# Attention beside a mixture of experts: stacked queries, keys and row maxima copied between on-chip tiles, and another order of the first loads and splits

## What was changed

The two DRAM tensors go. The columns of the query and key weights are put in another order on the host, so that a head's 16 rows lie on every fourth of 64 partitions and a copy from `stg` to `QS` or `KS` needs no pass through DRAM. The row maxima are copied from `mTs` directly. The staging of a batch waits for the copies of the batch before, and its place among the slots moves from 2 and 3 to 10 and 13. In the first stretch the shared weights are loaded ahead of the biases, GpSimd's memsets of `V` and `KS` wait for the layer norms, ScalarE splits the shared weights later, and VectorE computes their low part in GpSimd's place.

```diff
-        kind, b = {2: ("q", b + 3), 3: ("k", b + 3), 7: ("onT", b - 1), ...
+        kind, b = {10: ("q", b + 3), 13: ("k", b + 3), 7: ("onT", b - 1), ...
+    QK_MOVES = 16 * 12
+    def qk_moved(b):
+        return QK_MOVES * (b // 3 + 1) + (32 if b % 3 == 2 else 0)
...
-        sp.dma_start(bq[:, :], bqk).then_inc(b_in, 16)
+        sp.dma_start(raw[:, O_SGU:O_SD]..., wsgu).then_inc(w_in0, 16)
+        sp.dma_start(raw[0:SH, O_SD:NST]..., wsd).then_inc(w_in0, 16)
+        sp.dma_start(raw[:, O_WO:O_SGU]..., wo).then_inc(w_in0, 16)
         sp.dma_start(bv[:, :], ...)
         sp.dma_start(bo[:, :], ...)
-        (wo, wsgu, wsd)
+        sp.dma_start(bq[:, :], bqk).then_inc(b_in, 16)
...
-        def qk_write(b):
-            for w, (s0, ready) in enumerate(((0, stg_q), (2, stg_k))):
-                sp.wait_ge(ready, b + 1)
-                for s in (s0, s0 + 1):
-                    sp.dma_start(qk_d[b, s].rearrange("(k p) q -> p k q", p=P), raw32(stg[s][:, :, :]))\
-                      .then_inc(qk_w, 16)
-        def qk_read(b):
+        def qk_move(b):
             s = b % 3
-            sp.wait_ge(qk_w, 64 * (b + 1))
...
             if b >= 3:
                 sp.wait_ge(st_full, H * (b - 2))
-            for par in range(2):
-                for dst, parts in ((QS[s], (0, 1, 0)), (KS[s], (2, 2, 3))):
-                    for r, part in enumerate(parts):
-                        src = qk_d[b, part].rearrange("(k r d) q -> r d k q", r=2, d=HD)[par]
-                        lo = 64 * par + HD * r
-                        sp.dma_start(raw32(dst[lo:lo + HD, :, :]), src).then_inc(qk_in[s], 16)
+            for dst, parts, ready in ((QS[s], (0, 1, 0), stg_q), (KS[s], (2, 2, 3), stg_k)):
+                sp.wait_ge(ready, b + 1)
+                for par in range(2):
+                    for r, part in enumerate(parts):
+                        lo = 64 * par + HD * r
+                        sp.dma_start(raw32(dst[lo:lo + HD, :, :]),
+                                     raw32(stg[part][64 * par:64 * par + 64, :, :]))\
+                          .then_inc(qk_in[s], 16)
...
         def m_move(b):
             sp.wait_ge(m_ok, b + 1)
-            sp.dma_start(m_d[b], raw32(mTs[:, :])).then_inc(m_w, 16)
-            sp.wait_ge(m_w, 16 * (b + 1))
             for par in range(2):
-                src = m_d[b].rearrange("(k r) q -> r k q", r=2)[par:par + 1]
+                src = raw32(mTs[par:H:2, :])
...
+        pool.wait_ge(xn_ok, TILES)
         link(pool.memset(V[:, :, :, :, HD:32], 0.0))
...
-        link(pool.tensor_tensor(WSL[:, O_WO:O_SD], raw[:, O_WO:O_SD], raw32(WSH[:, O_WO:O_SD]),
-                                ALU.subtract))          # GpSimd; and the same for O_SD:NST
...
-        sc.wait_ge(w_in0, 48)                           # ScalarE, was behind xt_high(1)
+        sc.wait_ge(w_in0, 48)                           # now behind xt_high(7)
         nc.scalar.activation(WSH[:, O_WO:O_SD], raw[:, O_WO:O_SD], ACT.Copy)
         nc.scalar.activation(WSH[0:SH, O_SD:NST], raw[0:SH, O_SD:NST], ACT.Copy).then_inc(wsh_ok, 1)
...
-        logits(0)
         logits_t(2)
         logits_t(3)
+        logits(0)
...
-                sc.wait_ge(qk_w, 64 * b)
+                sc.wait_ge(qk_in[(b - 1) % 3], qk_moved(b - 1))
...
+        ve.wait_ge(wsh_ok, 2)                           # VectorE, behind xt_low(7)
+        low(WSL[:, O_WO:O_SD], raw[:, O_WO:O_SD], WSH[:, O_WO:O_SD])
+        low(WSL[0:SH, O_SD:NST], raw[0:SH, O_SD:NST], WSH[0:SH, O_SD:NST]).then_inc(wsl2_ok, 1)
...
-                ve.wait_ge(m_w, 16 * b)                 # VectorE, neg_max(b)
+                ve.wait_ge(m_in[(b - 1) % 3], 32 * ((b - 1) // 3 + 1))
...
+    head = np.arange(16).reshape(4, 2, 2).transpose(1, 2, 0)     # host: order of the weights' columns
+    order = (head[:, :, None, :] * 16 + np.arange(16)[None, None, :, None]).reshape(-1)
```

More of the change, by code:

```diff
@@ L63, in block_kernel @@
     xs_d = nc.dram_tensor("slot_rows", [REG + OVT * P, ROW], f32, kind="Internal").ap()
-    qk_d = nc.dram_tensor("qk_parts", [B, 4, 2 * P, SEQ], f32, kind="Internal").ap()
-    m_d = nc.dram_tensor("neg_max", [B, H, SEQ], f32, kind="Internal").ap()
     CHAINS = 2
@@ L223, in block_kernel @@
     sat_hi, sat_ok = sem("shared_actT_hi"), sem("shared_actT_ok")
-    stg_q, stg_k, qk_w = sem("q_staged"), sem("k_staged"), sem("qk_written")
+    stg_q, stg_k = sem("q_staged"), sem("k_staged")
     qk_in = [sem(f"qk_in{s}") for s in range(3)]
@@ L228, in block_kernel @@
     pv_ok, ot_ok, norm_ok = sem("pv_ok"), sem("ot_ok"), sem("norm_ok")
-    v_ok, m_ok, m_w = sem("v_ok"), sem("m_ok"), sem("m_written")
+    v_ok, m_ok = sem("v_ok"), sem("m_ok")
     ont_ok, base_ok, out_w = sem("onT_ok"), sem("base_ok"), sem("out_written")
@@ L252, in extra @@
         b, s = divmod(n, H)
-        kind, b = {2: ("q", b + 3), 3: ("k", b + 3), 7: ("onT", b - 1), 9: ("mT", b + 1), 11: ("o", b - 1),
+        kind, b = {10: ("q", b + 3), 13: ("k", b + 3), 7: ("onT", b - 1), 9: ("mT", b + 1), 11: ("o", b - 1),
                    14: ("v", b + 1)}.get(s, (None, 0))
@@ L349, in _ @@
             sp.dma_start(base[:, 4 * g:4 * g + 4, :], x_v[:, 4 * g:4 * g + 4, :]).then_inc(x_in[g], 16)
-        sp.dma_start(bq[:, :], bqk).then_inc(b_in, 16)
+        sp.dma_start(raw[:, O_SGU:O_SD].rearrange("p (c n) -> p c n", c=DC), wsgu).then_inc(w_in0, 16)
+        sp.dma_start(raw[0:SH, O_SD:NST].rearrange("p (c n) -> p c n", c=SC), wsd).then_inc(w_in0, 16)
+        sp.dma_start(raw[:, O_WO:O_SGU].rearrange("p (c n) -> p c n", c=DC), wo).then_inc(w_in0, 16)
         sp.dma_start(bv[:, :], bvo[0:1, :].broadcast_to([P, D])).then_inc(b_in, 16)
         sp.dma_start(bo[:, :], bvo[1:2, :].broadcast_to([P, D])).then_inc(b_in, 16)
-        sp.dma_start(raw[:, O_WO:O_SGU].rearrange("p (c n) -> p c n", c=DC), wo).then_inc(w_in0, 16)
-        sp.dma_start(raw[:, O_SGU:O_SD].rearrange("p (c n) -> p c n", c=DC), wsgu).then_inc(w_in0, 16)
-        sp.dma_start(raw[0:SH, O_SD:NST].rearrange("p (c n) -> p c n", c=SC), wsd).then_inc(w_in0, 16)
+        sp.dma_start(bq[:, :], bqk).then_inc(b_in, 16)
         FILLS = 16
@@ L414, in _ @@
                 fill_part(i)
-            qk_write(b)
-            qk_read(b)
+            qk_move(b)
         for i in range(12, FILLS):
@@ L420, in _ @@
             zero_sums(n)
-        qk_write(2)
         m_move(0)
-        qk_read(2)
+        qk_move(2)
         for b in range(B + 1):
-            if b + 3 < B:
-                qk_write(b + 3)
             if b + 1 < B:
@@ L435, in _ @@
             if b + 3 < B:
-                qk_read(b + 3)
+                qk_move(b + 3)
             if b in (B // 2, B // 2 + 1):
@@ L497, in _ @@
         last.then_inc(const_ok, 1)
-        pool.wait_ge(wsh_ok, 2)
         pool.wait_ge(const_ok, CONSTS)
-        link(pool.tensor_tensor(WSL[:, O_WO:O_SD], raw[:, O_WO:O_SD], raw32(WSH[:, O_WO:O_SD]),
-                                ALU.subtract))
-        pool.tensor_tensor(WSL[0:SH, O_SD:NST], raw[0:SH, O_SD:NST], raw32(WSH[0:SH, O_SD:NST]),
-                           ALU.subtract).then_inc(wsl2_ok, 1)
-        pool.wait_ge(wsl2_ok, 1)
         pool.wait_ge(b_in, 48)
-        pool.wait_ge(xn_ok, TILES)
         for t in range(TILES):
@@ L658, in scores @@
             if h == 0:
-                pe.wait_ge(qk_in[b % 3], 192 * (b // 3 + 1) + (32 if b % 3 == 2 else 0))
+                pe.wait_ge(qk_in[b % 3], qk_moved(b))
             if n == LEAD:
@@ L1024, in _ @@
         xt_high(1)
-        sc.wait_ge(w_in0, 48)
-        nc.scalar.activation(WSH[:, O_WO:O_SD], raw[:, O_WO:O_SD], ACT.Copy)
-        nc.scalar.activation(WSH[0:SH, O_SD:NST], raw[0:SH, O_SD:NST], ACT.Copy).then_inc(wsh_ok, 1)
         square_root(2)
@@ L1037, in _ @@
         xt_high(7)
-        logits(0)
+        sc.wait_ge(w_in0, 48)
+        nc.scalar.activation(WSH[:, O_WO:O_SD], raw[:, O_WO:O_SD], ACT.Copy)
+        nc.scalar.activation(WSH[0:SH, O_SD:NST], raw[0:SH, O_SD:NST], ACT.Copy).then_inc(wsh_ok, 1)
         logits_t(2)
         logits_t(3)
+        logits(0)
         def stage(which, b):
@@ L1701 @@
     gu, dn = a["ffn_w_gate_up"], a["ffn_w_down"]
+    head = np.arange(16).reshape(4, 2, 2).transpose(1, 2, 0)
+    order = (head[:, :, None, :] * 16 + np.arange(16)[None, None, :, None]).reshape(-1)
+    order = np.concatenate([order, D + order, np.arange(2 * D, 3 * D)])
     E, F = gu.shape[0], dn.shape[2]
@@ L1709 @@
         "gate": rows(a["ffn_gate_w"].T),
-        "wqkv": rows(a["attn_w_qkv"].T),
-        "bqk": np.ascontiguousarray(b[:2 * D].reshape(4, 128).T),
+        "wqkv": rows(a["attn_w_qkv"].T[:, order]),
+        "bqk": np.ascontiguousarray(b[order[:2 * D]].reshape(4, 128).T),
         "bvo": np.stack([b[2 * D:], a["attn_b_o"]]),
```

## The program it belongs to

```python
xn = layernorm(x)                                  # x: 8 x 256 tokens x 256, f32
# attention, 16 heads of 16
q, k, v = split_heads(xn @ w_qkv.T + b_qkv)
probs = softmax(q @ k.T / sqrt(16))
attn = merge_heads(probs @ v) @ w_o.T + b_o
# experts: 64, the 6 best of each token, width 176, and two shared ones (352)
topk_w, topk_ids = top_k(softmax(xn @ gate_w.T), 6)   # weights made to sum to 1
routed = sum over the 6 of topk_w * (silu(g) * u) @ w_down[e].T
shared = (silu(sg) * su) @ ws_down.T
out = x + attn + routed + shared
```

## The kernel as it stood

| | |
|---|---|
| time, median of 3 | 649.01 us (648.12 to 652.02) |
| profiled execution, own time | 644.33 us |
| its span | 642.6 us |
| TensorE matmul busy | 538.7 us (84%) |
| VectorE busy | 463.7 us (72%) |
| ScalarE busy | 372.6 us (58%) |
| GpSimd busy | 359.9 us (56%) |
| chain that ended last: TensorE, DMA, issue, VectorE | 32%, 25%, 14%, 12% |
| of it, DMA into `KS` from `qk_parts` | 7% |

### Profiler output for the unedited kernel

The page is one execution under the profiler, slowest core; times in us unless marked ns, Lnnn a source line. Parts: engine busy times, 40 slices in busy tenths (PEclk is TensorE's granted clock), DMA queues, the critical chain, the costliest instruction groups (busy, mean ns, idle before and its releaser), DMA issues.

```text
span 642.6 us, 13244 instructions
## 1 busy us (share of the span) xinstructions
PE 538.7 (84%) x4026; PEld 463.0 (72%) x4026; DVE 463.7 (72%) x1113; ACT 372.6 (58%) x772; POOL 359.9 (56%) x297
## 2 busy tenths in 40 slices
PE   1288989878888987969969998999999999999940
PEld 0168868765556654636659998999999899999830
DVE  6776888854686755746447887888888888888720
ACT  2244211223555644536757787888888788888720
POOL 6360723557777776000005677777776877776760
PEclk9888989977999978979998999999999999999975
DMA  8937989929789979562218999999999999999756
GB/s 270 320 132 133 289 252 194 363 76 246 188 249 267 189 250 246 91 124 83 74 45 215 236 254 220 249 241 246 245 239 251 244 239 258 248 251 241 162 67 131
DMA packets 104963, 133.61 MB, mean 208 GB/s; under 512 B 10306, under 2 KB 87266, under 8 KB 104664
## 3 DMA queue, kind: packets, MB, share of 16 engines
q1 hardware_dynamic: 81608, 100.81, 57.6%
q0 software_dynamic: 23312, 32.26, 27.6%
HBM read 71.80 MB, written 63.31 MB: 210 GB/s over the span
## 4 chain that ended last, share of the span: by engine, by line
PE 32%; DMA 25%; issue 14%; DVE 12%; SPq 6%; POOL 5%; ACT 3%; POOLq 0%; DVEq 0%; ACTq 0%
DMA out<-y,ids 8%; PE bank L609 7%; DMA KS<-qk_parts 7%; DMA sums<-y,ids 7%; PE bank L611 6%; PE bank L610 6%; SPq L397 4%; PE bank L683 3%; POOL out L572 3%; PE bank L699 3%; POOL sums L572 2%; DMA raw<-wsd 2%; PE bank L667 2%; DVE mx L1474 2%; PE bank L858 1%
## 5 line engine op out<-in xcount | busy, mean ns | idle before, releaser
L572 POOL DMA_INDIRECT out<-y,ids x64 | 103.6, 1619 | 123.8 <-ACT y L1147 90.0
L572 POOL DMA_INDIRECT sums<-y,ids x64 | 103.6, 1618 | 37.9 <-issue 17.2
L1474 DVE TENSOR_REDUCE mx<-bank 128x2 f32<-128x512 f32 x128 | 85.9, 690 | 50.1 <-PE bank L667 41.3
L555 POOL DMA_INDIRECT slot_rows<-XE,posi x96 | 92.6, 964 | 34.5 <-issue 34.5
L1092 ACT ACTIVATE EX<-bank 128x512 f32<-128x512 f32 x128 | 74.0, 597 | 51.2 <-PE bank L683 48.2
L609 PE MATMUL bank<-GH,xTH 128*128 128x352 f32 x256 | 93.8, 366 | 1.0 <-DVE xTL L1235 1.0
L609 PE MATMUL bank<-DH,aTH 88*128 88x256 f32 x256 | 74.8, 292 | 11.2 <-DVE aTL L1235 10.7
L611 PE MATMUL bank<-GH,xTL 128*128 128x352 f32 x256 | 83.1, 325 | 0.0
L610 PE MATMUL bank<-GL,xTH 128*128 128x352 f32 x256 | 82.6, 323 | 0.0
L667 PE MATMUL bank<-KS,QS 48*128 48x256 f32 x256 | 63.2, 341 | 15.6 <-DMA KS<-qk_parts 14.2
L611 PE MATMUL bank<-DH,aTL 88*128 88x256 f32 x256 | 72.4, 283 | 0.0
(11 more groups left out here) (154 smaller groups left out, 1395.9 us busy)
## 6 DMA issues: line engine op xcount, KB each, us to landing
raw<-wgu SPq DMA_DIRECT2D x64, 352.0 KB
slot_rows<-fill SPq DMA_DIRECT2D x64, 272.0 KB, 7.5
xin<-slot_rows SPq DMA_DIRECT2D x64, 272.0 KB
raw<-wd SPq DMA_DIRECT2D x64, 176.0 KB
QS<-qk_parts SPq DMA_DIRECT2D x48, 128.0 KB
KS<-qk_parts SPq DMA_DIRECT2D x48, 128.0 KB
sums<-fill SPq DMA_DIRECT2D x9, 256.0 KB, 7.0
base<-x SPq DMA_DIRECT2D x4, 512.0 KB, 9.3
```

The source lines that it names most:

```text
L555: pool.indirect_dma_start(xs_d, bass.IndirectOffsetOnAxis(ap=posi[:, i:i + 1], axis=0), XE[:, t, :], None).then_inc(scat_in, 16)
L572: pool.indirect_dma_start(sums[n], bass.IndirectOffsetOnAxis(ap=ids[:, c % 4, j:j + 1], axis=0), y[:, c % 4, j, :], None, compute_op=ALU.a ...
L1474: nc.vector.tensor_reduce(mx[:, b % 2, :, h], s_bank(n)[:, :] .rearrange("p (j n) -> p j n", j=2), AX.X, ALU.max, negate=True)\
```

## Measured

Slower: a run takes 2.5% more time than it did.

The changed kernel took 664.21 us (median of 10 runs, 660.22 to 672.93) beside 649.77 us of the kernel before (642.12 to 654.1): 1.0246 times as long, 95% interval 1.0196 to 1.0295. It is slower by 2.5%, where 634 us was forecast.

What follows compares the result with a forecast made beforehand. It took TensorE's waits for the query and key transfer and row maxima, and first-stretch waits ending on the chain, as what matters. Savings of 7 + 2 + 6 = 15 us gave 634 us, range 618 to 648 us.

Steps and rivals of the forecast that it cites:

- only a shorter landing matters: Attention heads: the query and key transfer keeps twelve issues and its start, so only a shorter landing helps TensorE's 14.2 us wait.
- 2 us for the row maxima: Attention heads: TensorE's 3.4 us wait for the row maxima loses one of two transfers, 2 us off.
- 6 us for the first stretch: First stretch: reordered loads and split take about 12 us off, some 6 us of moved work returns, 6 us net.
- the worst case: Attention heads: 6.1 us, the longest of TensorE's waits for the stacked queries and keys, within 14.2 us in all.
- The half-sure term: Attention heads: a shorter landing of the direct copies takes half of TensorE's 14.2 us wait, 7 us off.
- the size of the pieces: Query and key transfer: if pieces set the pace, landing falls by up to half and nearly all 14.2 us go.
- the sixteen destination partitions: Query and key transfer: if these set the pace, little of TensorE's 14.2 us wait goes.
- The other side that I named: On-chip copies land 4 us later per batch, next staging holds ScalarE: 20 us or more lost, about 663 us; slower by over 1%: 0.10.

## Review

### Why the prediction was wrong

**The main cause of the slowdown is that the projections of queries and keys moved out of the time in which TensorE has to wait for a batch's transfer anyway.** Before, these 24 matmuls sat in slots 2 and 3 of a batch, between the start of the transfer (slot 0) and the first scores that use it (slot 9); after, they sit in slots 10 and 13, behind those scores. The transfer needs 14 to 15.5 us in both kernels. TensorE has some 11 us of work in that time with the projections and 8 us without. Its waits for the transfer rise from 14.2 us to 37.0 us in the traces, and the kernel goes from 649.77 to 664.21 us. With the projections put back into slots 2 and 3, the copies left on chip, and a second set of staging tiles so that the early staging finds a free one, TensorE has 11.1 us of work in a transfer of 14.5 us again, the waits fall to 15.8 us, and the kernel takes 650.13 us.

**The step that failed: since the transfer keeps its start, only a shorter landing matters.** The forecast of 634 us took 7 us off for a shorter landing, 2 us for the row maxima and 6 us for the first stretch. I priced the transfer from its start to its landing and never asked what TensorE does in between. The sum had terms for what the transfer loses and none for the place of the projections, though the diff shows the slots in one line; that term measured 22.8 us of added waiting in the traces. The trace had the price: of the five waits before, the last took 6.1 us and the other four 0.9 to 3.2 us. I called 6.1 us the worst case. It is the case without projections, since in the last transfer no later batch is left to project.

**The half-sure term, 7 us from a shorter landing, was nothing.** I took the size of the pieces, 1 or 2 KB, as one of two things that may set the pace, and the sixteen destination partitions as the other. Pieces twice as large, read from on-chip tiles in place of DRAM, didn't shorten it: in the last transfer of either kernel, which runs without GpSimd's scatter of rows beside it, the DMA engines are nine tenths busy in most slices and move 98 to 158 GB/s in most of them, from DRAM in 1 KB pieces and on chip in 2 KB pieces alike. The size of the pieces and their source changed together, so this doesn't part the two. The traffic of the kernel before, 264.5 to 279.6 us, and of the changed kernel, 287.0 to 302.6 us, each in 40 slices (in the second the last four are weights that follow the copies):

```profile
DMA  0000189999999999999999999999999999999969
GB/s 0 0 0 0 35 247 255 171 163 111 141 141 106 103 103 103 125 147 122 152 125 128 152 122 133 136 130 152 111 98 106 98 122 149 130 158 140 149 157 372
...
DMA  0005578989998999999999999999999998989999
GB/s 0 0 0 179 173 226 173 152 100 137 116 147 105 121 131 142 110 131 121 142 110 121 142 126 121 137 121 158 126 126 116 173 124 122 144 157 335 387 235 254
```

The weights that follow in the same queue, to 128 and 88 partitions, run at 235 to 387 GB/s. That fits the sixteen destination partitions as the limit, but no run here changed their number, so it is not shown. The Trainium skill, "SBUF — State Buffer", section "Door 1: The DMA port swizzle", says that a transfer's rate follows the number of on-chip ports that its partitions reach, and gives 104 GB/s for partitions 0 to 15 and 328 GB/s for all 128, measured at 1 MiB. The rates of these traces, 98 to 158 GB/s for the copies and 235 to 387 GB/s for the weights, lie near and above the first and around the second.

The term of 2 us for the row maxima was right in direction: the waits for them, 3.4 us before, are gone.

**The other side that I named came by another road.** I gave 663 us to copies that land 4 us later per batch, with ScalarE held at the next staging. The time was 664.21 us, but the copies land no later, 14 to 15.5 us behind the first issue as before, and the staging wait came up once, 4.4 us, in the loop over tiles. That the two times agree is luck.

**The first stretch was right in direction.** The two waits that I named, ScalarE's 6.62 us for the last shared weight and the 6.64 us of layer norms beside GpSimd's split, are gone, and the routing's exponentials start at 43.70 in place of 51.62 us. At the start of the heads 3.2 us of that are left in the changed kernel (138.1 in place of 141.3 us), and 7.6 us where the new order stands alone in the kernel before, which then took 643.93 us beside 647.69 us, with an interval that reaches from 2.5% faster to 0.1% slower.

**The on-chip copy in itself is about even.** With the slots back and the new first stretch, the kernel with on-chip copies took 650.13 us, the one with the pass through DRAM 643.93 us; the ranges overlap, so that a cost or a gain of a few us is not excluded. Nor was the crowding of the later slots the cost: with half of the copies left out from the fourth batch on, and the slots late as in the changed kernel, the time was 620.57 us. That is 44 us less than the changed kernel: in the stretch of the heads 29.6 us less idle time of TensorE and 14.7 us less busy time, at a granted clock of 0.94 in place of 0.83.

**The clock doesn't make the loss, but it widens it between the traces.** The stretch of the heads, from the first transposed scores to the last, in the kernel before, in the changed kernel and with the projections put back (columns: stretch, its length, then busy us and instructions of PE, PEld, DVE, ACT and POOL, granted clock, DMA share, GB/s):

```profile
141.30:322.20 180.90, 154.72 (x1358) 103.62 (x1357) 110.44 (x221) 97.03 (x189) 86.68 (x91) 0.92 0.74 181
...
138.10:348.80 210.70, 165.54 (x1358) 110.15 (x1358) 109.28 (x221) 96.97 (x189) 86.34 (x90) 0.83 0.54 130
...
134.90:328.10 193.20, 168.69 (x1358) 113.16 (x1357) 110.46 (x221) 96.67 (x189) 86.73 (x91) 0.83 0.56 142
```

Of its length TensorE is idle for 26.2, 45.2 and 24.5 us: the idle time goes with the slots. It is busy for 154.7, 165.5 and 168.7 us with the same matmuls: the busy time goes with the granted clock and not with the slots. The clock of a whole run also differs between runs of one kernel: with the projections put back, 641.11 us came at 0.924 and 660.72 us at 0.894. Among runs at a clock of 0.909 to 0.916 the kernel before took 647.52 to 653.47 us (4 runs), the changed kernel 660.22 to 666.13 us (8 runs) and the kernel with the projections put back 648.65 to 652.61 us (3 runs), so the loss and its end stand at the same clock. Why a run is granted the one or the other clock stays open.

### What to carry to other kernels

A wait is the transfer's length less the work that the waiting engine has between its start and its use; when a change moves work, look on which side of the wait it comes to lie, even when the work itself is no longer or shorter. A transfer that shows waits of several sizes has the experiment in it: find out what the short ones have beside them that the long one lacks. And a path that makes its source buffer busy for longer (here the staging tiles, held until the copies land) can push the producer to a later place; here the early place was tried only together with a second set of staging tiles, and with the new first stretch, and there it cost nothing against the kernel before (650.13 us).

### What the runs showed that I had not expected

Issuing a DMA from one on-chip tile to another took SyncE 0.60 to 0.61 us, and from DRAM 0.43 to 0.48 us, for the same 128 KB. With twelve issues for a batch that is 2 us, about as much as the landing behind the last issue got shorter. The source is not what decides it alone: the row maxima of the kernel before, read from DRAM, took 0.61 us an issue as well (median of 16).

VectorE's layer norms of four tiles took 6.64 us beside GpSimd's split of the weights, and 1.38 us in the changed kernel, where GpSimd is idle at that time; VectorE then does the split itself in 3.03 us, which took GpSimd 4.23 us for its larger part alone.
